# A normalised-adjacency product with residual LayerNorm: first sums into pads, three fewer warm-up matmuls, low parts of strip 1 earlier, tail zeroing on GpSimd

## The chip, the cores and the metric

One core of a Trainium2 chip runs the whole program. The metric is the device time of one execution in microseconds, as the median of several. The engines named below are TensorE (PE, with its weight loads as PEld), VectorE (DVE), ScalarE (ACT), GpSimd (POOL) and SyncE (SP), which here issues nearly all DMAs.

## The reference, cut to what matters

```python
def reference(x, adj):                       # x 1354x512, adj 1354x1354, float32
    def _L0_gnn_ref(x, Coefficient2, A):
        def adjacent_mat(adj):
            adj = adj + jnp.eye(adj.shape[0], dtype=adj.dtype)
            deg = jnp.sum(adj, axis=1)
            dinv = jnp.where(deg > 0, deg ** (-0.5), 0.0).astype(adj.dtype)
            return dinv[:, None] * adj * dinv[None, :]
        adj = adjacent_mat((A_c + A_c.T) * 0.5)
        y = Coefficient2 @ adj
        y = y @ x
        return y
    x = _layernorm(x + _L0_gnn_ref(x, adj, adj), axis=-1)
```

With S = A + A^T + 2I, deg its row sums and dinv = deg^(-1/2), the result is LayerNorm(x + A (dinv S dinv) x), up to constant factors that cancel inside dinv S dinv.

## The kernel before, in words

**Tiling.** The 1354 rows are ten strips of 128 (0 to 9) and a tail of 74 (T = 10). Everything is multiplied as float32 split into a high and a low part (float32r tiles), so each product is three matmuls: high by high, high by low, low by high. The first pass computes u = (dinv S) x for the first 1024 columns of S: for each strip k, eight output tiles m = 0 to 7, each with its own PSUM bank, accumulate w_hi(k) with v_hi(k) (L829), w_hi(k) with v_lo(k) (L833) and w_lo(k) with v_hi(k) (L838). Here w = dinv S and v = x. A second pass does the 330 remaining columns (L777 to L779), a third multiplies A by u (L766 to L768), and the residual and LayerNorm follow tile by tile.

**What makes a strip ready.** Strips come in the order LOADS = 0 to 7, T, 8, 9; d is the place in it. SyncE loads the rows of A (the ring), the rows of A^T (AT) and of x for each d, and each of these has a semaphore. Then:

- GpSimd adds the diagonal into the ring strip (L387, called diag(d) here), waiting for the load alone, and after the sums raises deg to -1/2 (L391, pow(d)). It does diag and pow strictly in turn: diag(d+1) is behind pow(d) in its program.
- VectorE forms the sums A + A^T with their row totals (form_s, L569: one instruction for columns 0 to 1023, one for the last 331). The first one waits for diag(d). The second takes the first one's total in a pad column, so that its own total is deg. Then come mask (L576), the low part of the strip before (w_low(d-1), L614), inverse (dinv, L591), and x_low (v_lo, L583). For d = 0 and 1, w_first (L597) makes the first 256 columns of w_hi on VectorE, to start TensorE early.
- ScalarE makes v_hi (x_high, L454) and w_hi (w_high, L465). For d = 2 w_high has two pieces, columns 0 to 255 and 256 to 1023; TensorE waits for the second ahead of m = 2. w_low(d) waits for all of w_high(d).
- TensorE waits for w_hi, v_lo and w_lo of each strip piece by piece and in the fixed order of strips. Its matmuls are never reordered.

**Strip 0** is summed in four chunks, as its loads come in pieces: columns 128 to 511, 0 to 127 (whose A^T part TensorE transposes at L797), 512 to 1023, and the rest. The first three totals go into the tile sums, one instruction (L551) adds them into a pad of the ring, and the fourth chunk takes them in from there.

**Warming up.** TensorE first runs WARM = 8 matmuls of an identity (L763), the transpose at L797, and WARM2 = 14 more, then goes on to strip 0.

**The tail's operands.** t_hi, t_lo, v_hi[:, T] and v_x are used with all 128 partitions for the tail, and their partitions 96 to 127 are zeroed by VectorE at its very start (L536). TensorE waits for this at the tail of pass 1.

The order of VectorE's work, which the change edits, is this loop:

```python
            for d in range(NT):
                form_s(d)
                mask(d)
                if d >= 2:
                    w_low(d - 1)
                inverse(d)
                if d < 2:
                    w_first(d)
                x_low(d)
                if d == 0:
                    w_low(0)
            w_low(NT - 1)
```

Of the kernel before, what the change touches and what calls it, by code (L numbers as in the profile page):

```python
# [5 lines left out]
def gcn_residual_layernorm_kernel(nc: bass.Bass, x: bass.AP, adj: bass.AP, adjt: bass.AP, out: bass.AP):  # L6
# [8 lines left out]
    ALU = mybir.AluOpType  # L15
    ACT = mybir.ActivationFunctionType

    P = 128
    N, D = x.shape
    NT = (N + P - 1) // P  # L20
    FULL = NT - 1
    T = FULL
# [14 lines left out]
    TW = 1408  # L37
    RP = 384

    NP = N + 2  # L40
    SPLIT = 64
    KH = FULL // 2
    DUP1 = 48
    DUP2 = TAIL - DUP1
    WARM, WARM2 = 8, 14


    LOADS = [0, 1, 2, 3, 4, 5, 6, 7, T, 8, 9]
# [75 lines left out]
    with ctx:  # L124
        def sb(name, shape, dt=fp32):
            return ctx.enter_context(nc.sbuf_tensor(name, shape, dt))

        def sem(name):
            return ctx.enter_context(nc.semaphore(name))
# [3 lines left out]
        v_hi = sb("v_hi", [P, NT, D], f32r)  # L133
# [14 lines left out]
        S2 = sb("S2", [P, FULL, RW + 2])  # L148
        ident2 = sb("ident2", [P, P])
        ident = sb("ident", [P, P])  # L150
        sums = sb("sums", [P, 3])
        deg = sb("deg", [P, NT])
        positive = sb("positive", [P, NT])
        power = sb("power", [P, NT])
# [13 lines left out]
        res_here = [sem(f"res_here{e}") for e in range(NX)]  # L168
        fills = sem("fills")
        zeroed = sem("zeroed")  # L170
        consts = sem("consts")
        diag_done = sem("diag_done")
        block_turned = sem("block_turned")
        block_here = sem("block_here")
        s_done = sem("s_done")
        pad_done = sem("pad_done")
        mask_done = sem("mask_done")
        pow_done = sem("pow_done")
        dinv_done = sem("dinv_done")
# [45 lines left out]
        def words(ap):  # L225
            return ap.bitcast(fp32)
# [139 lines left out]
        @block.gpsimd  # L366
        def _(pool):
            nc.gpsimd.memset(ident2[:], 0.0).then_inc(fills, 1)
            nc.gpsimd.memset(mhalf[:], -0.5).then_inc(fills, 1)
            nc.gpsimd.memset(ident[:], 0.0).then_inc(fills, 1)  # L370
            pool.wait_ge(fills, 3)
            nc.gpsimd.affine_select(out=ident2[:], in_=ident2[:], compare_op=ALU.not_equal, fill=2.0, base=0,
                                    pattern=[[-1, P]], channel_multiplier=1).then_inc(consts, 1)
            nc.gpsimd.affine_select(out=ident[:], in_=ident[:], compare_op=ALU.not_equal, fill=1.0, base=0,
                                    pattern=[[-1, P]], channel_multiplier=1).then_inc(consts, 1)
            pool.wait_ge(consts, 2)
            for d in range(NT):
                k = LOADS[d]
                p, c = rows(k), k * P

                if d == 0:
                    pool.wait_ge(ca_here[0], 16)
                else:
                    pool.wait_ge(a_here[d], 16 if k < FULL else 32)

                eye = ident if d == 0 else ident2
                nc.gpsimd.tensor_tensor(ring_strip(d, p, c, c + p), ring_strip(d, p, c, c + p), eye[:p, :p],  # L387
                                        ALU.add).then_inc(diag_done, 1)

                pool.wait_ge(s_done, s_count(d))  # L390
                nc.gpsimd.tensor_tensor(power[:p, k:k + 1], deg[:p, k:k + 1], mhalf[:p, :],  # L391
                                        ALU.pow).then_inc(pow_done, 1)
            for i in range(NT):
                e = i % 2
                pool.wait_ge(mean_done, i + 1)
                nc.gpsimd.tensor_tensor(rstd[:, e:e + 1], mv[:, e, 1:2], mhalf[:, :],  # L396
                                        ALU.pow).then_inc(rstd_done, 1)
# [133 lines left out]
        @block.vector  # L531
        def _(dve):

            nc.vector.memset(AT[:, :, N:N + 1], 0.0).then_inc(zeroed, 1)
            for tile in (t_hi, t_lo, v_hi[:, T, :], v_x):
                nc.vector.memset(words(tile[96:P, :]), 0.0).then_inc(zeroed, 1)  # L536


            def form_s(d):
                k = LOADS[d]  # L540
                p = rows(k)
                for c, (c0, c1) in enumerate(chunks(d)):
                    if c1 < N:
                        total = sums[:, c:c + 1] if d == 0 else ring_strip(d, p, N, N + 1)
                    else:
                        total = deg[:p, k:k + 1]
                        c1 = N + 1
                        dve.wait_ge(s_done, s_count(d) - 1)
                        if d == 0:

                            nc.vector.tensor_scalar(ring_strip(0, P, N, N + 1), sums[:, 0:1], sums[:, 1:2],  # L551
                                                    sums[:, 2:3], ALU.add, ALU.add).then_inc(pad_done, 1)
                            dve.wait_ge(pad_done, 1)
                            dve.wait_ge(zeroed, 1)
                    other = AT[:p, k, c0:c1]
                    if d == 0:
                        piece = max(0, c - 1)
                        dve.wait_ge(ca_here[piece], 16)
                        dve.wait_ge(ct_here[piece], 32 if piece == 2 else 16)
                        if c == 1:  # L560
                            dve.wait_ge(diag_done, 1)
                            dve.wait_ge(block_turned, 1)
                            other = bank[1][:, 0:P]
                    else:
                        dve.wait_ge(diag_done, d + 1)
                        dve.wait_ge(a_here[d], 16 if k < FULL else 32)
                        dve.wait_ge(at_here[d], 16 if k < FULL else 32)
                    dst = S2[:, k, c0 - SW:c1 - SW] if c0 >= SW and k < FULL else ring_strip(d, p, c0, c1)
                    nc.vector.scalar_tensor_tensor(dst, ring_strip(d, p, c0, c1), 1.0, other, ALU.mult, ALU.add,  # L569
                                                   accum_out=total).then_inc(s_done, 1)  # L570
# [97 lines left out]
            for d in range(NT):  # L668
                form_s(d)
                mask(d)  # L670
                if d >= 2:
                    w_low(d - 1)
                inverse(d)
                if d < 2:
                    w_first(d)
                x_low(d)
                if d == 0:
                    w_low(0)
            w_low(NT - 1)
            dve.wait_ge(dinv_done, NT)  # L680
            for k in range(3):
# [78 lines left out]
        def _(pe):  # L760
# [40 lines left out]
            for n, k in enumerate(PASS1):  # L801
                first, last = n == 0, n == NT - 1
                if k == T:
                    pe.wait_ge(zeroed, 5)
                    pe.wait_ge(x_packed, 64)
                    pe.wait_ge(t_packed, 32)
                    for m in range(G1):
                        ins = packed_product(bank[m][:, :], m * P, P, T, first, last)
                    ins.then_inc(p1_done, 1)
                    continue  # L810
                if last:

                    pe.wait_ge(x_lo_done, loaded(k) + 1)
                    pe.wait_ge(w_hi_done, all_of(hi_pieces, k))
                    pe.wait_ge(w_lo_done, all_of(lo_pieces, k))
                    for m in range(G1):
                        product(bank[m][:, :], slot1(w_hi, k, m * P, m * P + P), slot1(w_lo, k, m * P, m * P + P),
                                v_hi[:, k, :], v_lo[:, k, :], first, last).then_inc(p1_acc, 1)
                    continue

                pe.wait_ge(x_hi_done, loaded(k) + 1)
                for m in range(G1):
                    for c0, c1 in first_pieces(k):
                        if c0 == m * P:
                            pe.wait_ge(w_first_done, count(first_pieces, k, c0))
                    for c0, c1 in hi_pieces(k):
                        if c0 == m * P:
                            pe.wait_ge(w_hi_done, count(hi_pieces, k, c0))
                    nc.tensor.matmul(bank[m][:, :], slot1(w_hi, k, m * P, m * P + P), v_hi[:, k, :],  # L829
                                     start=first, stop=False)  # L830
                pe.wait_ge(x_lo_done, loaded(k) + 1)
                for m in range(G1):
                    nc.tensor.matmul(bank[m][:, :], slot1(w_hi, k, m * P, m * P + P), v_lo[:, k, :],  # L833
                                     start=False, stop=False)
                for c0, c1 in lo_pieces(k):
                    pe.wait_ge(w_lo_done, count(lo_pieces, k, c0))
                    for m in range(c0 // P, c1 // P):
                        ins = nc.tensor.matmul(bank[m][:, :], slot1(w_lo, k, m * P, m * P + P), v_hi[:, k, :],  # L838
                                               start=False, stop=False)
                ins.then_inc(p1_done, 1)  # L840
# [123 lines left out]
```

## Time and profile before

| what | us |
|---|---|
| median of 3 runs | 173.3 (173.01 to 173.56) |
| the profiled execution, its own time | 172.96 |
| its span | 171.2 |
| PE busy | 165.1 (96% of the span) |
| DVE busy | 106.2 (62%) |
| ACT busy | 53.2 (31%) |
| POOL busy | 23.5 (14%) |

The profiled execution lies 0.34 us below the median, and its span leaves out 1.76 us around the first and the last instruction. Busy shares are averages over the three passes; the question of each stretch is which engine TensorE would wait for there. The start of an instruction in a row is counted from the start of the span.

### The profile page before, as it was taken

To read this page: it belongs to the slowest core of one execution; us is meant where nothing else is said; L and a number is where in the kernel's file an instruction comes from. 1 tells how busy PE (TensorE), PEld (TensorE's weight loads), DVE (VectorE), ACT (ScalarE), POOL (GpSimd) and SP (SyncE) were. 2 spreads that over 40 slices of the span, in tenths; PEclk is the share of its full clock that TensorE was granted. 3 is DMA by queue.
4 is the path that set the end of the run, shared out by engine and by line. 5 is a ranking of instruction groups with operands and counts; after the bars stand their busy time and mean duration, and the time that the engine had idled before them with its cause. 6 is when DMAs were issued, how large, how long until landed. Compare 5 with 4: busy or idle time off the path is not lost.

```text
span 171.2 us, 2314 instructions
## 1 busy us (share of the span) xinstructions
PE 165.1 (96%) x849; PEld 145.0 (85%) x849; DVE 106.2 (62%) x208; ACT 53.2 (31%) x76; POOL 23.5 (14%) x42
## 2 busy tenths in 40 slices
PE   6999999999999999999999999999999999999990
PEld 6988888888888888999988888889999988888880
DVE  6798996978998239285146178455312347677542
ACT  2144444434442339282137221111132311110002
POOL 2213431432441000000000011010000001211101
PEclk9999999999999999999999999999999999999999
DMA  5999999999982900003002004311210001441111
GB/s 158 400 413 412 406 407 411 409 244 289 413 235 60 298 0 0 4 13 84 0 0 59 16 0 123 123 61 65 68 56 0 0 4 61 123 123 61 61 65 63
DMA packets 9276, 24.77 MB, mean 145 GB/s; under 512 B 1302, under 2 KB 1814, under 8 KB 9264
## 3 DMA queue, kind: packets, MB, share of 16 engines
q1 hardware_dynamic: 8832, 24.03, 41.1%
q10 hardware_dynamic: 432, 0.58, 1.0%
q8 instruction: 7, 0.11, 0.3%
q14 instruction: 5, 0.04, 0.1%
HBM read 20.32 MB, written 2.88 MB: 136 GB/s over the span
## 4 chain that ended last, share of the span: by engine, by line
PE 96%; DVE 1%; POOL 0%; issue 0%; ACT 0%; POOLq 0%; ACTq 0%
PE bank L766 12%; PE bank L768 12%; PE bank L767 12%; PE bank L829 10%; PE bank L838 10%; PE bank L833 10%; PE bank L779 7%; PE bank L777 7%; PE bank L778 7%; PE bank L763 4%; PE bank L773 2%; PE bank L772 2%; PE bank L789 2%; PE bank L784 1%; PE bank L783 1%
## 5 line engine op out<-in xcount | busy, mean ns | idle before, releaser
L483 ACT ACTIVATE w_hi<-AT 128x640 fp32r<-128x640 f32 (+1 forms) x21 | 15.5, 742 | 42.8 <-PE bank L768 30.9
L766 PE MATMUL bank<-u_hi,w_hi 128*128 128x512 f32 (+1 forms) x65 | 25.3, 389 | 0.0
L768 PE MATMUL bank<-u_hi,w_lo 128*128 128x512 f32 (+1 forms) x65 | 25.1, 386 | 0.0
L767 PE MATMUL bank<-u_lo,w_hi 128*128 128x512 f32 (+1 forms) x65 | 25.1, 386 | 0.0
L637 DVE TENSOR_TENSOR w_lo<-AT,w_hi 128x640 fp32r<-128x640 f32 (+1 forms) x21 | 17.2, 823 | 10.2 <-ACT w_hi L483 10.1
L396 POOL TENSOR_TENSOR rstd<-mv,mhalf 128x1 f32<-128x1 f32 x11 | 6.0, 550 | 109.6 <-DVE mv L657 109.6
L829 PE MATMUL bank<-v_hi,w_hi 128*128 128x512 f32 x72 | 17.9, 391 | 0.0
L838 PE MATMUL bank<-v_hi,w_lo 128*128 128x512 f32 x72 | 17.8, 389 | 0.0
L833 PE MATMUL bank<-v_lo,w_hi 128*128 128x512 f32 x72 | 17.8, 389 | 0.0
L833 PEld LDWEIGHTS bank<-v_lo,w_hi 128*128 128x128 f32 x72 | 13.5, 188 | 2.8
L838 PEld LDWEIGHTS bank<-v_hi,w_lo 128*128 128x128 f32 x72 | 13.5, 188 | 2.9
L829 PEld LDWEIGHTS bank<-v_hi,w_hi 128*128 128x128 f32 x72 | 13.4, 188 | 2.8
L777 PE MATMUL bank<-w_hi,v_hi 128*128 128x330 f32 x48 | 15.0, 312 | 0.0
L778 PE MATMUL bank<-w_lo,v_hi 128*128 128x330 f32 x48 | 15.0, 312 | 0.0
L779 PE MATMUL bank<-w_hi,v_lo 128*128 128x330 f32 x48 | 15.0, 312 | 0.0
L768 PEld LDWEIGHTS bank<-u_hi,w_lo 128*128 128x128 f32 x65 | 12.2, 188 | 2.5
L645 DVE TENSOR_TENSOR xs<-bank,xs 128x512 f32<-128x512 f32 x10 | 6.9, 688 | 11.9 <-PE bank L773 9.7
L766 PEld LDWEIGHTS bank<-u_hi,w_hi 128*128 128x128 f32 x65 | 12.2, 188 | 2.4
L767 PEld LDWEIGHTS bank<-u_lo,w_hi 128*128 128x128 f32 x65 | 12.2, 188 | 2.3
L465 ACT ACTIVATE w_hi<-ring_early,dinv 128x1024 fp32r<-128x1024 f32 (+2 forms) x8 | 8.3, 1044 | 13.1 <-DVE dinv L591 13.1
L621 DVE SCALAR_TENSOR_TENSOR w_lo<-S,dinv,w_hi 128x330 fp32r<-128x330 f32 x10 | 5.4, 560 | 9.2 <-ACT w_hi L470 9.2
L454 ACT ACTIVATE v_hi<-xs 128x512 fp32r<-128x512 f32 (+1 forms) x11 | 6.9, 630 | 11.2 <-DMA xs<-in_x 11.0
(94 smaller groups left out, 292.3 us busy)
## 6 DMA issues: line engine op xcount, KB each, us to landing
AT<-in_adjt SPq DMA_DIRECT2D x9, 677.0 KB, 16.8
xs<-in_x SPq DMA_DIRECT2D x21, 256.0 KB, 4.4
ring_early<-in_adj SPq DMA_DIRECT2D x7, 677.0 KB, 17.2
out<-xs SPq DMA_DIRECT2D x11, 256.0 KB, 2.0
ring_own<-in_adj SPq DMA_DIRECT2D x2, 677.0 KB, 11.3
ring_own<-in_adj SPq DMA_DIRECT2D x2, 256.0 KB, 3.9
t_hi<-t_hi SPq DMA_DIRECT2D x2, 253.9 KB
ring_own<-in_adj SPq DMA_DIRECT2D x1, 338.5 KB
```

What stands on the lines that cost most here:

```text
L465: nc.scalar.activation(slot1(w_hi, k, c0, c1), ring_strip(d, P, c0, c1), ACT.Copy, scale=dinv[:, k:k + 1]).then_inc(w_hi_done, 1)
L483: nc.scalar.activation(at_part(w_hi, n), at_source(n), ACT.Copy).then_inc(h_hi_done, 1)
L637: nc.vector.tensor_tensor(at_part(w_lo, n), at_source(n), words(at_part(w_hi, n)), ALU.subtract).then_inc(h_lo_done, 1)
L766: nc.tensor.matmul(dst, hi, v_high, start=first, stop=False)
L767: nc.tensor.matmul(dst, hi, v_low, start=False, stop=False)
L768: return nc.tensor.matmul(dst, lo, v_high, start=False, stop=last)
L777: nc.tensor.matmul(dst, v_high[:, c], hi, start=first, stop=False)
L778: nc.tensor.matmul(dst, v_high[:, c], lo, start=False, stop=False)
L779: return nc.tensor.matmul(dst, v_low[:, c], hi, start=False, stop=last)
L829: nc.tensor.matmul(bank[m][:, :], slot1(w_hi, k, m * P, m * P + P), v_hi[:, k, :], start=first, stop=False)
L833: nc.tensor.matmul(bank[m][:, :], slot1(w_hi, k, m * P, m * P + P), v_lo[:, k, :], start=False, stop=False)
L838: ins = nc.tensor.matmul(bank[m][:, :], slot1(w_lo, k, m * P, m * P + P), v_hi[:, k, :], start=False, stop=False)
```

## The change

It has four parts. Strip 0's totals of the first two chunks go straight into the ring's two pad columns and that of the third into a pad of AT; the fourth chunk then runs over both pads (332 columns), and the instruction at L551 with its wait is gone. WARM2 is 11 in place of 14. VectorE does w_low(1) right after x_low(1), ahead of form_s(2), and no longer inside strip 2. The four memsets of the tail's operands are taken from the start of VectorE and put on GpSimd behind pow(1), each waiting for the one before by a semaphore.

```diff
--- before.py
+++ after.py
@@ -37,12 +37,13 @@
     TW = 1408
     RP = 384
 
+
     NP = N + 2
     SPLIT = 64
     KH = FULL // 2
     DUP1 = 48
     DUP2 = TAIL - DUP1
-    WARM, WARM2 = 8, 14
+    WARM, WARM2 = 8, 11
 
 
     LOADS = [0, 1, 2, 3, 4, 5, 6, 7, T, 8, 9]
@@ -148,7 +149,6 @@
         S2 = sb("S2", [P, FULL, RW + 2])
         ident2 = sb("ident2", [P, P])
         ident = sb("ident", [P, P])
-        sums = sb("sums", [P, 3])
         deg = sb("deg", [P, NT])
         positive = sb("positive", [P, NT])
         power = sb("power", [P, NT])
@@ -168,12 +168,12 @@
         res_here = [sem(f"res_here{e}") for e in range(NX)]
         fills = sem("fills")
         zeroed = sem("zeroed")
+        tail_zeroed = sem("tail_zeroed")
         consts = sem("consts")
         diag_done = sem("diag_done")
         block_turned = sem("block_turned")
         block_here = sem("block_here")
         s_done = sem("s_done")
-        pad_done = sem("pad_done")
         mask_done = sem("mask_done")
         pow_done = sem("pow_done")
         dinv_done = sem("dinv_done")
@@ -390,6 +390,12 @@
                 pool.wait_ge(s_done, s_count(d))
                 nc.gpsimd.tensor_tensor(power[:p, k:k + 1], deg[:p, k:k + 1], mhalf[:p, :],
                                         ALU.pow).then_inc(pow_done, 1)
+                if d == 1:
+
+                    pool.wait_ge(pow_done, 2)
+                    for n, tile in enumerate((t_hi, t_lo, v_hi[:, T, :], v_x)):
+                        nc.gpsimd.memset(words(tile[96:P, :]), 0.0).then_inc(tail_zeroed, 1)
+                        pool.wait_ge(tail_zeroed, n + 1)
             for i in range(NT):
                 e = i % 2
                 pool.wait_ge(mean_done, i + 1)
@@ -531,27 +537,22 @@
         @block.vector
         def _(dve):
 
-            nc.vector.memset(AT[:, :, N:N + 1], 0.0).then_inc(zeroed, 1)
-            for tile in (t_hi, t_lo, v_hi[:, T, :], v_x):
-                nc.vector.memset(words(tile[96:P, :]), 0.0).then_inc(zeroed, 1)
+            nc.vector.memset(AT[:, :, N:NP], 0.0).then_inc(zeroed, 1)
 
 
             def form_s(d):
                 k = LOADS[d]
                 p = rows(k)
                 for c, (c0, c1) in enumerate(chunks(d)):
-                    if c1 < N:
-                        total = sums[:, c:c + 1] if d == 0 else ring_strip(d, p, N, N + 1)
+                    if d == 0 and c == 2:
+                        dve.wait_ge(zeroed, 1)
+                        total = AT[:, 0, N:N + 1]
+                    elif c1 < N:
+                        total = ring_strip(d, p, N + c, N + c + 1)
                     else:
                         total = deg[:p, k:k + 1]
-                        c1 = N + 1
+                        c1 = N + 2 if d == 0 else N + 1
                         dve.wait_ge(s_done, s_count(d) - 1)
-                        if d == 0:
-
-                            nc.vector.tensor_scalar(ring_strip(0, P, N, N + 1), sums[:, 0:1], sums[:, 1:2],
-                                                    sums[:, 2:3], ALU.add, ALU.add).then_inc(pad_done, 1)
-                            dve.wait_ge(pad_done, 1)
-                            dve.wait_ge(zeroed, 1)
                     other = AT[:p, k, c0:c1]
                     if d == 0:
                         piece = max(0, c - 1)
@@ -668,14 +669,14 @@
             for d in range(NT):
                 form_s(d)
                 mask(d)
-                if d >= 2:
+                if d >= 3:
                     w_low(d - 1)
                 inverse(d)
                 if d < 2:
                     w_first(d)
                 x_low(d)
-                if d == 0:
-                    w_low(0)
+                if d < 2:
+                    w_low(d)
             w_low(NT - 1)
             dve.wait_ge(dinv_done, NT)
             for k in range(3):
@@ -801,7 +802,7 @@
             for n, k in enumerate(PASS1):
                 first, last = n == 0, n == NT - 1
                 if k == T:
-                    pe.wait_ge(zeroed, 5)
+                    pe.wait_ge(tail_zeroed, 4)
                     pe.wait_ge(x_packed, 64)
                     pe.wait_ge(t_packed, 32)
                     for m in range(G1):
```

On **GpSimd** the piece of its program around strips 1 and 2 (a diag, a pow, then what is new, then the diag of strip 2) reads, as a difference:

```order
 L387 TENSOR_TENSOR ring_own<-ring_own,ident 128x128
 L391 TENSOR_TENSOR power<-deg,mhalf 128x1
+L397 MEMSET t_hi 32x1408
+L397 MEMSET t_lo 32x1408
+L397 MEMSET v_hi 32x512
+L397 MEMSET v_x 32x512
 L387 TENSOR_TENSOR ring_early<-ring_early,ident 128x128
 L391 TENSOR_TENSOR power<-deg,mhalf 128x1
```

Four memsets now stand between pow(1) and diag(2).

On **VectorE** the stretch from x_low(1) to x_low(2) was this before (S, deg and positive belong to strip 2, the w_lo row to strip 1):

```order
L583 TENSOR_TENSOR v_lo<-xs,v_hi 128x512
L569 SCALAR_TENSOR_TENSOR ring_early<-ring_early,AT 128x1024
L569 SCALAR_TENSOR_TENSOR S,deg<-ring_early,AT 128x331
L576 TENSOR_SCALAR positive<-deg 128x1
L614 SCALAR_TENSOR_TENSOR w_lo<-ring_own,dinv,w_hi 128x1024
L591 TENSOR_SCALAR dinv<-power,positive 128x1
L583 TENSOR_TENSOR v_lo<-xs,v_hi 128x512
```

and is this in the change:

```order
L584 TENSOR_TENSOR v_lo<-xs,v_hi 128x512
L615 SCALAR_TENSOR_TENSOR w_lo<-ring_own,dinv,w_hi 128x1024
L570 SCALAR_TENSOR_TENSOR ring_early<-ring_early,AT 128x1024
L570 SCALAR_TENSOR_TENSOR S,deg<-ring_early,AT 128x331
L577 TENSOR_SCALAR positive<-deg 128x1
L592 TENSOR_SCALAR dinv<-power,positive 128x1
L584 TENSOR_TENSOR v_lo<-xs,v_hi 128x512
```

The w_lo row of strip 1 moved from behind strip 2's sums to ahead of them.

## Rows read from the trace of the kernel before

**Rows 1.** The page: busy us of each engine, and DMA GB/s in 40 slices.
```profile
PE 165.1 (96%) x849; PEld 145.0 (85%) x849; DVE 106.2 (62%) x208; ACT 53.2 (31%) x76; POOL 23.5 (14%) x42
...
GB/s 158 400 413 412 406 407 411 409 244 289 413 235 60 298 0 0 4 13 84 0 0 59 16 0 123 123 61 65 68 56 0 0 4 61 123 123 61 61 65 63
```
**Rows 2.** Everything TensorE waited for (engine, line, releaser: us, times, longest).
```profile
PE bank L763 <- POOL ident L372: 1.7, 1, 1.7
```
**Rows 3.** Timeline of the start (start us, us, what): warm-up, strip 0.
```profile
1.70 3.78 PE L763 MATMUL bank<-ident 128*128 128x128 f32 x16 [1.70 <-POOL ident L372]
...
6.78 0.27 DVE L551 TENSOR_SCALAR ring_own<-sums 128x1 f32<-128x1 f32 x1
7.09 0.50 DVE L569 SCALAR_TENSOR_TENSOR S<-ring_own,AT 128x331 f32<-128x331 f32 x1
...
8.52 0.48 DVE L597 TENSOR_SCALAR w_hi<-ring_own,dinv 128x128 fp32r<-128x128 f32 x2
...
8.99 1.69 PEld L829 LDWEIGHTS bank<-v_hi,w_hi 128*128 128x128 f32 x8
```
**Rows 4.** The chain of waits, the second warm-up alone.
```profile
5.70 3.57 PE bank L763 x28
```
**Rows 5.** Timeline, strip 1 and GpSimd up to diag(2).
```profile
9.12 0.80 POOL L387 TENSOR_TENSOR ring_own<-ring_own,ident 128x128 f32<-128x128 f32 x1 [0.88 <-DMA ring_own<-in_adj]
...
11.06 1.21 DVE L569 SCALAR_TENSOR_TENSOR ring_own<-ring_own,AT 128x1024 f32<-128x1024 f32 x1
...
11.42 0.63 ACT L454 ACTIVATE v_hi<-xs 128x512 fp32r<-128x512 f32 x1 [1.78 <-DMA xs<-in_x]
...
12.90 0.56 POOL L391 TENSOR_TENSOR power<-deg,mhalf 128x1 f32<-128x1 f32 x1 [2.98 <-DVE S L569]
...
13.42 0.46 POOL L387 TENSOR_TENSOR ring_early<-ring_early,ident 128x128 f32<-128x128 f32 x1
...
13.74 1.12 ACT L465 ACTIVATE w_hi<-ring_own,dinv 128x256 fp32r<-128x256 f32 x2 [1.69 <-DVE dinv L591]
```
**Rows 6.** GpSimd's groups by form in the first 5 us (count, busy, mean ns).
```profile
L368 POOL MEMSET ident<- 128x128 f32 x1 | 0.2, 205 | 0.3 <-POOLq L952 0.3
...
L369 POOL MEMSET mhalf<- 128x1 f32 x1 | 0.1, 99 | 0.0
```
**Rows 7.** Timeline, GpSimd's first instruction behind a wait on its own results.
```profile
1.35 0.29 POOL L372 TENSOR_SCALAR_AFFINE_SELECT ident<-ident 128x128 f32<-128x128 f32 x1 [0.24 <-POOL ident L370]
```
**Rows 8.** Timeline, strips 1 and 2: the sums, w_low(1), w_high(2), and TensorE's loads.
```profile
14.85 1.23 DVE L569 SCALAR_TENSOR_TENSOR ring_early<-ring_early,AT 128x1024 f32<-128x1024 f32 x1
...
16.75 1.28 DVE L614 SCALAR_TENSOR_TENSOR w_lo<-ring_own,dinv,w_hi 128x1024 fp32r<-128x1024 f32 x1
17.22 1.14 POOL L387 TENSOR_TENSOR ring_early<-ring_early,ident 128x128 f32<-128x128 f32 x1
...
18.08 1.71 PEld L838 LDWEIGHTS bank<-v_hi,w_lo 128*128 128x128 f32 x8
...
18.19 1.34 ACT L465 ACTIVATE w_hi<-ring_early,dinv 128x256 fp32r<-128x256 f32 x2 [2.14 <-DVE dinv L591]
18.84 1.23 DVE L569 SCALAR_TENSOR_TENSOR ring_early<-ring_early,AT 128x1024 f32<-128x1024 f32 x1
18.98 2.83 SPq L291 DMA_DIRECT2D xs<-in_x  x1
...
19.83 1.77 PEld L829 LDWEIGHTS bank<-v_hi,w_hi 128*128 128x128 f32 x8
```
**Rows 9.** Timeline, strips 3 to 5: where VectorE again waits for a load.
```profile
22.16 1.15 ACT L465 ACTIVATE w_hi<-ring_early,dinv 128x1024 fp32r<-128x1024 f32 x1 [2.11 <-DVE dinv L591]
...
23.46 1.77 PEld L838 LDWEIGHTS bank<-v_hi,w_lo 128*128 128x128 f32 x8
...
25.27 1.77 PEld L829 LDWEIGHTS bank<-v_hi,w_hi 128*128 128x128 f32 x8
...
28.11 1.23 DVE L569 SCALAR_TENSOR_TENSOR ring_early<-ring_early,AT 128x1024 f32<-128x1024 f32 x1 [1.29 <-DMA AT<-in_adjt]
```
**Rows 10.** Timeline, GpSimd's diag(0).
```profile
4.43 0.46 POOL L387 TENSOR_TENSOR ring_own<-ring_own,ident 128x128 f32<-128x128 f32 x1 [2.53 <-DMA ring_own<-in_adj]
```

## The prediction

> **What bounds the kernel now.** First the busy shares [rows 1]: TensorE is at work in 165.1 of 171.2 us, so nothing shortens the kernel that does not start TensorE's matmuls earlier, remove some, or shorten the end. Then what TensorE waits for [rows 2]: one entry, 1.7 us at the very start, for the identity. After it the matmuls follow each other without a gap, and a strip of pass 1 takes 24 of them in 5.44 us (the loads of two strips start at 19.83 and 25.27 [rows 8, 9]). This has two sides. A start earlier by x is x off the end, if every later operand is there x earlier too; and any operand that comes late is paid in full, since there is no gap in which to catch up. So I read the timelines of the first strips for how much spare time each operand has.
>
> I make the sum against the profiled execution's own 172.96 us and then set it on the median of 173.3; a change carries over one to one. I call no change what is within 0.3%, 172.8 to 173.8, about what a measurement of this kernel can tell.
>
> **Part one and two: strip 0 and the warm-up.** The second warm-up's 14 matmuls leave 28 records in 3.57 us [rows 4], 0.255 us a matmul. Three fewer free TensorE 0.77 us earlier. Strip 0's first load starts at 8.99 [rows 3], while w_first(0) started at 8.52; its two pieces took 0.48, so the first was there near 8.79. Warming up, not data, set 8.99, with about 0.15 to spare once a semaphore has passed. On the data's side L551 goes: 7.09 - 6.78 = 0.31 us off VectorE's chain [rows 3]. The last pieces of strip 0 come in just about then, so I bound this part by 0.24 and 0.31. The start then moves by 0.15 + 0.24 to 0.15 + 0.31, some **0.42 us**; the other 0.35 of the shorter warm-up would have been waiting. That this gives 0.42 at the end needs strips 1 and 2 to be ready as much earlier.
>
> **Strip 1.** form_s(1) started at 11.06 [rows 5], right behind w_low(0). With VectorE 0.24 to 0.31 earlier it is held by its A^T rows. Its A rows came at 9.12 (diag(1) was waiting for the DMA) and its x rows, which are issued last, at 11.42 [rows 5]; x is 256 KB (128 x 512 x 4 bytes) at 400 to 413 GB/s [rows 1], 0.64 us, so A^T was there at about 10.8. So strip 1 moves by 0.24, and pow(1) ends at 12.90 + 0.56 - 0.24 = **13.22**.
>
> **Part four: the memsets on GpSimd.** On VectorE they ran before any load had come, so taking them away there gains nothing but a free engine. On GpSimd they now stand between pow(1) and diag(2), and form_s(2) waits for diag(2). Before, diag(2) started right at the end of pow(1), at 13.42, and took 0.46 [rows 5]. No row shows a long memset on GpSimd. The nearest: 128x128 took 205 ns and 128x1 took 99 ns [rows 6], so 106 ns for 127 further columns, 0.83 ns a column. By that 1408 columns take 0.10 + 1.17 = 1.27 us, 512 take 0.52, and the four 2 x 1.27 + 2 x 0.52 = 3.58 us. Lower bound: no fixed part, 3840 x 0.83 = 3.2. Upper: no fixed part in the 128x128 at all, 205 / 128 = 1.6 ns a column, 6.1 us. I take 3.58, as the 128x1 rows show that the fixed part is real. Each memset, and diag(2), also waits for a semaphore of GpSimd's own: five waits. The nearest row is an idle time of 0.24 us ahead of L372 [rows 7], with other setting up in it; the least would be 0.04 (VectorE between L551's end at 7.05 and 7.09 [rows 3]). I take 0.08 each, 0.4 in all, bounds 0.2 and 1.2. So diag(2) starts at 13.22 + 3.58 + 0.4 = 17.2 and ends at 17.66; form_s(2) starts at **17.7**, where it was 14.85 [rows 8].
>
> **Part three: w_low(1).** It now runs when w_high(1) is done: 13.74 + 1.12 - 0.24 = 14.62 [rows 5], so from about 14.7 to 16.0 (1.28 [rows 8]). Alone it would let form_s(2) start at 16.0. It is hidden in the wait for diag(2). What it is worth: before, w_low(1) ended at 18.03 and TensorE's loads for it began at 18.08 [rows 8]. No spare time at all, so an earlier start would have ended there. Its stall is gone; what is late next is strip 2.
>
> **Strip 2.** In strip 1 no w_low stood between sums and dinv, as now in strip 2: w_high followed the start of form_s by 13.74 - 11.06 = 2.68 [rows 5]. Both pieces of w_high(2) take 1.34 [rows 8]. So its second piece is there at 17.7 + 2.68 + 1.34 = 21.72, and TensorE's load for m = 2 follows at 21.78. Before, that load was the third of eight in 1.81 us from 19.83: 20.28 [rows 8]. It is **1.5 us** later. A matmul's records overlap the one before by some 0.2 us, so up to 0.2 of it may be hidden; I take 1.4. The 0.42 at the start is inside this number: TensorE merely comes earlier to the same wait.
>
> **Behind strip 2.** form_s(3) starts about 21.1 instead of 18.84 [rows 8], and w_low(2), which started 1.90 after form_s(2) before (16.75 - 14.85) and follows form_s(3) likewise, runs 23.0 to 24.3; TensorE wants it at 23.46 + 1.4 = 24.9 [rows 9]. w_high(3) started 3.32 after form_s(3): now 24.4 to 25.6, wanted at 25.27 + 1.4 = 26.7 [rows 9]. So nothing else is late, with 0.6 and 1.1 us to spare, and VectorE's period of 4.1 us against TensorE's 5.44 adds 1.3 a strip. At strip 5 VectorE used to wait 1.29 us for a load [rows 9], so there it makes good half the delay. SP's load of x behind x_low(2) moves from 18.98 to about 21.2, but that issue took 2.83 us because its queue was full [rows 8]; it should end at the same time. If it did not, x for strip 7 has some 20 us of cover.
>
> **Sum.** Nothing at the start (swallowed), +1.4 at strip 2, 0 behind: 172.96 + 1.4 = 174.4 for a profiled execution, **174.7** on the median, 0.8% slower. Bounds: memsets 3.2, waits 0.2 and 0.2 more hidden: +0.6, 173.9. Waits of 0.24 each: +2.2, 175.5.
>
> **Where a rule and the rows are weighed.** diag(0) ran at 4.43 for 0.46 us [rows 10], beside VectorE's memsets. In the change VectorE is free then and starts strip 0's first sums, two inputs from SBUF, at about the same moment. diag(3) took 1.14 us, starting in w_low(1), which ran to 18.03 [rows 8]: it seems to have stood until VectorE was done. The Trainium skill (SBUF — State Buffer, section Who interferes with whom) says that a VectorE instruction with two SBUF inputs contends with a GpSimd instruction that reads SBUF, and not with one that only writes; the row of diag(3) agrees with the first half. By the rule diag(0) may come up to 0.5 us later, which speaks against this change: the 0.3 us of strip 0 would go, strip 1 would be where it was, and the end 0.24 later still, 174.9. By its second half the memsets run freely beside w_low(1). By the bare rows I keep 174.7, since whichever of the two starts first is not shown, and the range holds both.
>
> **Rivals.**
> - The memsets end early enough (chance 0.22): not slower. If pow(1) to diag(2) takes under 2.5 us, diag(2) is done before w_low(1) and form_s(2) starts at 16.0; the load for m = 2 comes at 16.0 + 2.68 + 1.34 + 0.06 = 20.08 against 20.28: 0.2 us faster, 173.1. If w_high's pieces are a little shorter the whole 0.42 comes, 172.9; over 0.3% would need 0.52, more than the start can give, so only 0.05 of this is faster. For it: GpSimd's spans are rough, and only 32 partitions are written. Against: 205 ns against 99, as above; 2.5 us with 0.4 of waits and 0.4 of fixed parts leaves 0.44 ns a column, half of what those rows show.
> - A memset is held for the time of w_low(1), or costs more per column (0.10): +1.28, 176.0. For it: diag(3) was held in that way; against: a memset reads nothing.
> - TensorE's clock falls in the new gap (0.04). The first 16 records took 3.78 us, 0.236 each, against 0.1275 in the second warm-up [rows 3, 4]: half speed for the first 3.8 us, behind an idle start. As long a stretch again would cost 1.9 us, 176.6. Against: the gap is some 1.5 us in a busy engine.
>
> **The numbers.** Forecast 0.64; the rivals 0.22, 0.10 and 0.04. Slower is the forecast, the second and the third, 0.78; within 0.3%, 0.17; faster 0.05. The range takes the forecast's 173.9 to 175.5, down to 172.8 for most of the first rival, up to 176.0 for about half of the second, and leaves out between 1 and 2 in 10.
>
> **What the profile will show.** If right: four MEMSET rows on GpSimd of about 1.27, 1.27, 0.52 and 0.52 us from 13.3; form_s(2) near 17.7, idle before it, released by GpSimd; TensorE idle about 1.2 to 1.9 us in all ahead of L829 of strip 2, as the first new entry among its waits, released by ScalarE's w_hi; strip 0's first load near 8.6; no wait of TensorE behind strip 2. Wrong, if form_s(2) starts by 16.2, if TensorE shows no wait for w_hi, or if PE's waits lie at strip 0 or 3.

## The result and the profile after

The changed kernel takes 175.06 us (median of 5 runs, 175.02 to 175.37) against 173.01 us of the kernel before, a ratio of 1.0119 with a 95% interval of 1.0107 to 1.0131: **2.05 us slower**. The forecast was 174.7 us in a range of 172.8 to 176.0. One execution each of e5, e6 and e7 below (179.24, 341.26 and 179.19 us; e6's is its profiled one) fell in a slow state and is left out of the medians and ratios.

The profiled execution has a span of 173.0 us; over the five runs the span's median is 172.7, where the kernel before has 171.2 to 171.4 as medians of the rounds below. So 1.4 us of the 2.05 lie inside the span. The other 0.6 lie outside it: device time less span is 2.4 us in place of 1.8.

What TensorE waited for, and the heads of the chain that ended last, in the profile after:

```profile
PE bank L830 <- DVE w_hi L598: 1.8, 2, 1.0
PE bank L764 <- POOL ident L372: 1.7, 1, 1.7
PE bank L830 <- ACT w_hi L471: 0.4, 1, 0.4
```

Before, there was the wait for the identity alone [rows 2]. Three waits are new: two for VectorE's w_first (strips 0 and 1), one for ScalarE's w_hi at strip 2. The timeline (start us, us, what) shows how they come about:

```profile
4.47 0.45 POOL L387 TENSOR_TENSOR ring_own<-ring_own,ident 128x128 f32<-128x128 f32 x1 [2.59 <-DMA ring_own<-in_adj]
4.64 0.71 DVE L570 SCALAR_TENSOR_TENSOR ring_own<-ring_own,AT 128x384 f32<-128x384 f32 x1 [3.75 <-DMA AT<-in_adjt]
...
7.00 0.50 DVE L570 SCALAR_TENSOR_TENSOR S<-ring_own,AT 128x332 f32<-128x332 f32 x1 [0.41 <-DMA AT<-in_adjt]
...
8.83 1.66 PEld L830 LDWEIGHTS bank<-v_hi,w_hi 128*128 128x128 f32 x8 [1.19 <-ACT v_hi L460]
...
9.58 0.64 POOL L387 TENSOR_TENSOR ring_own<-ring_own,ident 128x128 f32<-128x128 f32 x1 [1.44 <-DMA ring_own<-in_adj]
...
13.16 0.55 POOL L391 TENSOR_TENSOR power<-deg,mhalf 128x1 f32<-128x1 f32 x1 [2.94 <-DVE S L570]
...
13.77 1.27 POOL L397 MEMSET t_hi<- 32x1408 f32 x1
...
14.00 1.20 DVE L598 TENSOR_SCALAR w_hi<-ring_own,dinv 128x256 fp32r<-128x256 f32 x1
...
15.10 1.31 POOL L397 MEMSET t_lo<- 32x1408 f32 x1
...
15.31 1.68 PEld L830 LDWEIGHTS bank<-v_hi,w_hi 128*128 128x128 f32 x8 [1.19 <-issue]
...
15.71 1.27 DVE L615 SCALAR_TENSOR_TENSOR w_lo<-ring_own,dinv,w_hi 128x1024 fp32r<-128x1024 f32 x1
...
16.47 0.52 POOL L397 MEMSET v_hi<- 32x512 f32 x1
...
17.05 0.52 POOL L397 MEMSET v_x<- 32x512 f32 x1
...
17.65 0.46 POOL L387 TENSOR_TENSOR ring_early<-ring_early,ident 128x128 f32<-128x128 f32 x1
18.14 1.23 DVE L570 SCALAR_TENSOR_TENSOR ring_early<-ring_early,AT 128x1024 f32<-128x1024 f32 x1 [1.15 <-POOL ring_early L387]
...
20.83 1.34 ACT L471 ACTIVATE w_hi<-ring_early,dinv 128x256 fp32r<-128x256 f32 x2 [4.36 <-DVE dinv L592]
...
22.22 1.23 PEld L830 LDWEIGHTS bank<-v_hi,w_hi 128*128 128x128 f32 x6 [0.47 <-ACT w_hi L471]
...
27.13 1.77 PEld L830 LDWEIGHTS bank<-v_hi,w_hi 128*128 128x128 f32 x8
```

Read it from the bottom. Strip 3's loads start at 27.13 where they started at 25.27 [rows 9], and 1.8 us is also what the span grew by. The loads of strip 2 for m = 2 and on start at 22.22 against 20.28 [rows 8]. They follow w_hi of strip 2 (20.83 to 22.17), that follows the sums, and the sums begin at 18.14 because diag(2) was done at 18.11. VectorE had been idle for 1.15 us. diag(2) stands behind four memsets, 13.77 to 17.57. At strip 1, w_first took 1.20 us where it took 0.35 before:

```profile
13.74 0.35 DVE L597 TENSOR_SCALAR w_hi<-ring_own,dinv 128x256 fp32r<-128x256 f32 x1
```

This execution had strip 1's rows of A at 9.58, later than the 8.9 to 9.3 of the other profiles here, and is 0.3 us longer than the median span.

### The profile page after: what moved, and what is told of

It is laid out like the page before. It is cut to its first block, busy times and chain, and to the rows that moved or that the text cites. A ratio compares the mean times of both kernels' runs of the same rounds, so it can differ in the third digit from the quotient of the medians.

```text
span 173.0 us, 2301 instructions
## 1 busy us (share of the span) xinstructions
PE 164.7 (95%) x843; PEld 143.5 (83%) x843; DVE 103.6 (60%) x203; ACT 52.8 (31%) x76; POOL 26.8 (15%) x46
## 4 chain that ended last, share of the span: by engine, by line
PE 85%; DMA 4%; POOL 3%; issue 2%; DVE 2%; SPq 2%; ACT 1%; DVEq 0%; ACTq 0%; POOLq 0%
PE bank L767 12%; PE bank L769 12%; PE bank L768 12%; PE bank L830 8%; PE bank L834 7%; PE bank L839 7%; PE bank L780 7%; PE bank L779 7%; PE bank L778 7%; DMA AT<-in_adjt 4%; PE bank L774 2%; PE bank L773 2%; PE bank L790 2%; POOL t_lo L397 1%; POOL t_hi L397 1%
## 5 line engine op out<-in xcount | busy, mean ns | idle before, releaser
L830 PE MATMUL bank<-v_hi,w_hi 128*128 128x512 f32 x72 | 18.4, 395 | 2.3 <-DVE w_hi L598 1.8
L391 POOL TENSOR_TENSOR power<-deg,mhalf 128x1 f32<-128x1 f32 (+1 forms) x11 | 6.0, 549 | 27.2 <-DVE S L570 24.4
```

## The experiments

Each kernel was timed in five rounds beside the kernel before. Unless said otherwise they start from the changed kernel. A version can have more executions than rounds.

| kernel | us | ratio to before (95%) | median span | outside the span |
|---|---|---|---|---|
| before | 173.0 to 173.2 | | 171.2 to 171.4 | 1.8 |
| the change | 175.06 | 1.0119 (1.0107 to 1.0131) | 172.7 | 2.4 |
| e1, memsets on VectorE | 173.23 | 1.0009 (0.9998 to 1.0019) | 171.3 | 1.9 |
| e2, memsets behind pow(7) | 174.76 | 1.0093 (1.0064 to 1.0123) | 172.3 | 2.4 |
| e3, before with GpSimd memsets | 177.19 | 1.0225 (1.0191 to 1.0259) | 175.05 | 2.2 |
| e4, one memset behind pow(1) | 174.23 | 1.0077 (1.0057 to 1.0098) | 171.7 | 2.6 |
| e5, memsets wait for w_first(1) | 175.59 | 1.0163 (1.0127 to 1.0199) | 173.2 | 2.4 |
| e6, warm-up of 14 | 175.02 | 1.0105 (1.0087 to 1.0122) | 172.6 | 2.4 |
| e7, w_low(1) back | 177.00 | 1.0236 (1.0198 to 1.0274) | 174.5 | 2.4 |
| e8, tiny memsets on GpSimd | 173.53 | 1.0023 (1.0009 to 1.0036) | 171.45 | 2.05 |
| e9, tiny memsets on VectorE | 175.14 | 1.0102 (1.0088 to 1.0116) | 173.0 | 2.1 |
| e10, A^T of strip 0 by ScalarE | 173.39 | 1.0006 (0.9995 to 1.0018) | 171.4 | 2.0 |
| e11, memsets in GpSimd's first gaps | 173.51 | 1.0021 (1.0001 to 1.0040) | 171.05 | 2.4 |
| e12, e10 and tiny memsets | 173.13 | 0.9993 (0.9983 to 1.0002) | 171.1 | 2.0 |

### Is it the memsets, and is it their place?

**e1** leaves them on VectorE.

```diff
+            for tile in (t_hi, t_lo, v_hi[:, T, :], v_x):
+                nc.vector.memset(words(tile[96:P, :]), 0.0).then_inc(tail_zeroed, 1)
...
-                if d == 1:
-                    pool.wait_ge(pow_done, 2)
...
```

> The change without its fourth part: the memsets stay at VectorE's start. Theory 1 (the GpSimd memsets in front of diag(2) cost it all): form_s(2) starts right behind w_low(1), near 16.0 to 16.4, TensorE waits for nothing at strip 1, at most 0.2 us at strip 2; 172.6 to 173.1, ratio to before 0.998 to 1.000. Rival (the later loads of strip 1, seen in the profile of the change, come from the other three parts and are what costs): TensorE still waits at strips 1 and 2, 173.6 or more.

173.23 us, 0.1 above what was expected and not clear of the kernel before. The later rows of strip 1 were not there (9.05), so they are no product of the other parts. The fourth part holds the whole loss, 1.4 us inside the span and 0.5 outside. In the profile TensorE starts strips 0, 1 and 2 0.24 to 0.28 us earlier than before (PEld rows, start us):

```profile
8.75 1.69 PEld L826 LDWEIGHTS bank<-v_hi,w_hi 128*128 128x128 f32 x8 [0.61 <-issue]
...
14.11 1.77 PEld L826 LDWEIGHTS bank<-v_hi,w_hi 128*128 128x128 f32 x8
...
19.55 1.80 PEld L826 LDWEIGHTS bank<-v_hi,w_hi 128*128 128x128 f32 x8
```

The lead is kept to the last store, issued at 168.50 against 168.76, and yet both spans are 171.2 us: the end of the span came 0.26 us later behind it in this execution. No time is gained: the median spans are 171.3 and 171.2 us in these rounds. Why the lead is not seen in them stays open.

**e2** keeps them on GpSimd, six strips later.

```diff
-                if d == 1:
+                if d == 7:
...
-                    pool.wait_ge(pow_done, 2)
+                    pool.wait_ge(pow_done, 8)
```

> The memsets stay on GpSimd but behind pow(7) in place of pow(1). Theory 1 (their place costs, not their engine): same time as with the memsets on VectorE, 172.6 to 173.1; diag(8) comes some 4 us late, which strip 8's spare time covers. Rival (GpSimd is the wrong engine for them anywhere: diag of the next strip is late and TensorE waits there): 174 or more, with a wait of TensorE in strip T or 8.

A miss: 174.76 us (173.89 to 175.43). By its profile GpSimd's memsets run from 40.77, and diag(8) is late once more:

```profile
44.99 1.22 DVE L570 SCALAR_TENSOR_TENSOR ring_own<-ring_own,AT 74x1024 f32<-74x1024 f32 x1 [2.77 <-POOL ring_own L387]
```

VectorE stood 2.77 us for it, and TensorE 1.5 us for w_hi of strip 8, at 54.14. I had taken the spare time to grow by 1.3 us a strip; but from strip 5 on VectorE waits for loads, and it does not grow there. The rival's form holds (the next diag is late), its reason not, as e11 shows.

**e11** puts three memsets ahead of diag(0) and t_lo behind it, in stretches in which GpSimd waited for loads and sums.

```diff
+            for n, tile in enumerate((t_hi, v_hi[:, T, :], v_x)):
+                nc.gpsimd.memset(words(tile[96:P, :]), 0.0).then_inc(tail_zeroed, 1)
+                pool.wait_ge(tail_zeroed, n + 1)
             for d in range(NT):
...
+                if d == 0:
+                    pool.wait_ge(diag_done, 1)
+                    nc.gpsimd.memset(words(t_lo[96:P, :]), 0.0).then_inc(tail_zeroed, 1)
+                    pool.wait_ge(tail_zeroed, 4)
```

> The memsets on GpSimd, but before pow(0): three ahead of diag(0), while it would wait for the first load, and t_lo behind diag(0), while it would wait for strip 0's sums. Theory 1 (the place costs, not the engine): no wait of TensorE at strips 1 and 2, span 171.2 to 171.5 as with the memsets on VectorE; with 2.4 outside the span 173.6 to 173.9, with 1.9 there 173.2. Rival (GpSimd is too slow for the gaps, 2.5 us each): diag(0) is late and strip 0 with it, span 171.8 or more.

The span is 171.05 us, 0.3 below that of before in the same rounds, and TensorE waits for nothing behind the identity. So GpSimd can do this work at no cost inside the span; the place behind pow(1) costs. The total is 173.51 against 173.22, as 2.4 us lie outside.

### The lock at strip 1

**e4** leaves only t_hi's memset behind pow(1), the others behind pow(7).

```diff
-                if d == 1:
+                if d in (1, 7):
...
```

> Only the first memset (t_hi, 1.27 us) is behind pow(1), the three others behind pow(7). diag(2) then ends near 15.6, before w_low(1). Theory 2 (the lock: w_first(1), 0.35 us before and 1.20 us in the change, stands while GpSimd's memset writes): w_first(1) still takes about 1.2 us, TensorE waits 0.8 to 1.0 us for it at strip 1, and w_low(1) and form_s(2) are 0.8 late; 173.7 to 174.0. Rival (only diag(2) matters, the long w_first(1) is hidden): 172.6 to 173.1, as with no memset at this place.

174.23 us. diag(2) ended at 15.74, w_low(1) only at 16.83, so diag(2) set nothing; still:

```profile
13.41 1.27 POOL L396 MEMSET t_hi<- 32x1408 f32 x1
13.63 1.20 DVE L597 TENSOR_SCALAR w_hi<-ring_own,dinv 128x256 fp32r<-128x256 f32 x1
```

w_first(1) ended at 14.83, 0.15 us behind the memset's 14.68, and TensorE began strip 1 at 14.94 in place of 14.11 (e1). Theory 2 holds in its mechanism, a second one, which delays strip 1 by 0.8 us. In the span it cost 0.4 (171.7 against 171.3). Another 0.7 us is again outside, and puts the total above the 173.7 to 174.0 of theory 2. Every profile shows the same: w_first(1) took 1.19 or 1.20 us in the six with a long memset beside it (the change, e3, e4, e6, e7, e9) and ended 0.14 to 0.16 us behind that memset, and it took 0.35 us in the eight others.

**e5** starts the memsets behind w_first(1).

```diff
-                    pool.wait_ge(pow_done, 2)
+                    pool.wait_ge(w_first_done, 3)
```

> The change with one wait more: GpSimd's memsets start when w_first(1) is done, and no longer lock it. Theory 1 (the end is set by diag(2) alone, the wait at strip 1 is swallowed): w_first(1) takes 0.35 us again and TensorE's wait at strip 1 goes, but the memsets and diag(2) are 0.4 to 0.6 us later, so TensorE waits more at strip 2 and the time rises: 175.4 to 175.7. Rival (the lock at strip 1 adds to the end): 0.8 us off, 174.3.

175.59 us, as theory 1 has it. w_first(1) is back at 0.35 us (13.50 to 13.85) and strip 1 starts at 14.11. The memsets start at 13.91, diag(2) at 17.75, the loads for m = 2 at 22.32, where TensorE is still late. So in the change the lock is swallowed by the wait for diag(2), and removing it by a wait makes things worse.

### The other parts inside the change

**e6** has `WARM2 = 14` again.

> The change with the long warming up (14) put back. Theory 1: strip 0 starts 0.15 to 0.25 us later, which the wait at strip 2 swallows; 175.0 to 175.2, the time of the change. Rival (the shorter warm-up leaves a gap that costs, by the clock or otherwise): 174.6 or less.

175.02 us, the change's own time: whatever the start gives is swallowed at strip 2.

**e7** has w_low(1) back inside strip 2, and **e3** is the kernel before with the fourth part alone.

```diff
-                if d >= 3:
+                if d >= 2:
                     w_low(d - 1)
...
-                if d < 2:
-                    w_low(d)
+                if d == 0:
+                    w_low(0)
```

> The change with its third part undone: w_low(1) again inside strip 2. Theory 1: w_low(1) ends near 21.0, 2.3 us behind what TensorE wants even with strip 1 held by the lock, as with the memsets alone; 176.3 to 177.9. Rival (the move is worth nothing here, since form_s(2) waits for diag(2) anyway): 175.1.

e3, against the kernel before:

```diff
-            for tile in (t_hi, t_lo, v_hi[:, T, :], v_x):
-                nc.vector.memset(words(tile[96:P, :]), 0.0).then_inc(zeroed, 1)
...
+                if d == 1:
+                    pool.wait_ge(pow_done, 2)
...
```

> The kernel before with the fourth part alone. Theory 1: diag(2) is 3.9 us late, form_s(2) starts near 17.7 to 18.1 in place of 14.85, and here w_low(1) is behind it: it ends near 21.0, where TensorE wants it at 18.1 (or 0.8 later if strip 1 is held by the late w_first(1)): 2.8 to 3.2 us slower than before, 175.8 to 176.3, so more than with all four parts. Rival (the delay is the same 2.0 with or without the move of w_low(1)): 175.0.

177.00 and 177.19 us. But the runs of each fall into two groups. e3's spans are 174.1 to 174.4 in three runs, 2.9 to 3.2 above before's 171.2 and near the 2.8 to 3.2 worked out, and 175.7 to 175.8 in three. Of all six executions of e7, three have 174.0 to 174.5 and three 175.6 to 176.0. Within the change, then, the third part is worth 1.3 to 1.8 us in the span (172.7 against the first group), and 2.9 to 3.3 us against the second: it keeps w_low(1) out of the wait for diag(2). The long ones show a lower mean granted clock, 0.987 to 0.990 against 0.996 and more. The windows of e7's profiled execution (us; busy and count of PE, PEld, DVE, ACT, POOL; granted clock; DMA) say where:

```profile
18.00:20.00 2.00, 0.90 (x4) 0.40 (x3) 1.93 (x6) 0.00 (x0) 0.35 (x1) 1.00 1.06 412
20.00:22.00 2.00, 0.97 (x2) 0.83 (x3) 2.00 (x4) 0.86 (x2) 1.29 (x2) 0.71 0.99 401
22.00:24.00 2.00, 2.00 (x6) 1.56 (x5) 1.93 (x6) 0.99 (x2) 0.39 (x1) 0.50 1.06 421
24.00:26.00 2.00, 2.00 (x9) 1.61 (x9) 2.00 (x4) 0.93 (x1) 1.23 (x2) 0.93 1.00 404
```

and so does its row for w_lo's loads behind the gap:

```profile
21.03 3.06 PEld L839 LDWEIGHTS bank<-v_hi,w_lo 128*128 128x128 f32 x8 [2.55 <-DVE w_lo L615]
```

After 2.55 us without a load the granted clock fell to 0.50, the lower level (1.2 GHz), and eight loads took 3.06 us where they take 1.77. In e3's profile the gap was 2.60 us; the first eight loads behind it still took 1.81 us and the next eight 3.19. This is my third rival, seen where the gap is longer: it costs 1.6 to 1.7 us, near the 1.9 estimated, in half the executions. Two of e5's six have the long span too (174.9 and 175.0 against 173.1 to 173.3), at mean granted clocks of 0.985 and 0.984; the gap of 2.04 us is from its profile, one in which the clock held. None of the change's five shows it; the gaps in its profile are 1.19, 1.19 and 0.82 us.

### The time outside the span

**e8** is e1 with four one-column memsets on GpSimd behind pow(1); **e9** is the change with four at VectorE's start.

```diff
+                if d == 1:
+                    pool.wait_ge(pow_done, 2)
+                    for n in range(4):
+                        nc.gpsimd.memset(scratch[:, n:n + 1], 0.0).then_inc(tiny, 1)
+                        pool.wait_ge(tiny, n + 1)
```

> The change with its memsets on VectorE, and four memsets of one column into a tile of their own on GpSimd behind pow(1), each with its wait. They take some 0.7 us in all, so diag(2) is still done before w_low(1). For the 0.6 us by which the time outside the span grew in the three kernels with the long memsets on GpSimd and the other three parts: theory 3 (GpSimd's longer program costs it, whatever the memsets do): spans as with the memsets on VectorE, 171.2 to 171.6, but 2.4 to 2.6 us outside the span in place of 1.9; 173.7 to 174.0. Rival (the long memsets themselves or the late strip 2 cost it): 1.9 outside, 173.2.

```diff
             nc.vector.memset(AT[:, :, N:NP], 0.0).then_inc(zeroed, 1)
+            for n in range(4):
+                nc.vector.memset(scratch[:, n:n + 1], 0.0).then_inc(tiny, 1)
```

> The change, with four memsets of one column into a tile of their own at VectorE's start, where its four long ones stood. Everything about strips 1 and 2 should be as in the change (span 172.5 to 173.0). For the time outside the span (1.8 us before, 2.4 in the change, 2.1 with GpSimd's memsets alone, 1.9 to 2.05 with memsets at VectorE's start): theory 4 (it goes with instructions taken from VectorE's program or its start): 1.9 to 2.1 outside, 174.7. Rival: 2.4, 175.1.

e8: 2.05 outside, 0.16 more than e1. GpSimd's longer program alone does not make 2.4. Its four rows of 0.61 us in all also price a memset's wait for the one before at 0.05. e9: 2.1 outside, 0.3 less than the change and as theory 4 has it, but the span is 0.3 longer and the total the same. In e9's profile the span ends 2.8 us behind the issue of the last store (170.13); that stretch is 2.7 or 2.8 us in e1, e8 and e10 too, and 2.4 in all other profiles. What sets it stays open. So neither theory 3 nor theory 4 explains the total. What goes with the part outside, in most of the profiles, is the number of transfers of the two instruction queues that lie inside the span. The page of the change:

```profile
q8 instruction: 6, 0.10, 0.2%
q14 instruction: 4, 0.03, 0.1%
```

Ten, with 2.4 us outside; likewise in e2, e4, e5, e7 and e11 (2.4 to 2.6). Twelve before (1.8), eleven in e1, e3, e8, e9, e10 and e12 (1.9 to 2.2). But e6 has eleven as well (7 and 4), with 2.4 outside, so the sum alone does not order the kernels. The count of q14 does: it is 5 in before, e1, e8, e9, e10 and e12 (1.8 to 2.1 us outside) and 4 in all the others (2.2 to 2.6). It goes with the length of VectorE's program, 207 to 211 instructions by the pages of the first six and 203 or 204 in the others. e9 is the one test of that: four more instructions on VectorE, a fifth transfer, 0.3 us less outside. That a missing transfer comes ahead of the span and delays its start is what I take from this; it was not shown.

### Towards a faster version

**e10** is e1 with `CUT = 1354`: ScalarE issues all of strip 0's A^T, where SyncE issued the last 84 columns. **e12** adds e9's four tiny memsets.

> The change with its memsets on VectorE, and the last 84 columns of strip 0's A^T rows issued by ScalarE together with the 246 before them, where SyncE issued them fourth. With the memsets on VectorE TensorE waits 0.4 us for strip 0, whose last chunk waits for these rows until 7.0. Theory: they land by 6.7, strip 0 starts up to 0.3 us earlier and SyncE's later loads 0.45 earlier: 172.7 to 173.0, faster than before by 0.1 to 0.3 us. Rival (the last rows are held by the DMA engines, not by their issue): 173.2, as without it.

> The kernel with memsets on VectorE and all of strip 0's A^T issued by ScalarE, plus four memsets of one column at VectorE's start, as in the last test. Theory 4 (VectorE's program, longer again than before's, takes back the 0.2 to 0.3 us outside the span without adding to the span): 1.8 outside, span 171.2 to 171.4, 173.0 to 173.2, equal to before or 0.1 faster. Rival (what leaves the outside comes back in the span, as in the last test, where 0.3 less outside stood beside 0.3 more span): the sum stays at 173.4.

e10: in its profile the last chunk's sums start at 6.78 and strip 0 at 8.61, 0.14 us ahead of e1. The time is 173.39 us, no gain and a miss. e12: 173.13 us, as theory 4 had it, at a ratio of 0.9993 (0.9983 to 1.0002), not clear of no change; but 2.0 us lie outside where theory 4 had 1.8, and only four of its 12 executions are at 1.74 to 1.79. No version beats the kernel before.

## Why the prediction held, and where it did not

**Strip 2, the term that carries the sum: right.** pow(1) to diag(2) was forecast as 3.98 us and was 3.94 (13.71 to 17.65). The memsets were to take 1.27, 1.27, 0.52 and 0.52; they took 1.27, 1.31, 0.52 and 0.52. From the start of the sums to the load for m = 2 it was 4.08, as forecast. In the profile of the change all of this began 0.49 us late, at a pow(1) that ended at 13.71 and not 13.22, so that this load came 1.94 us later than before and not 1.5. In e9's profile, where the same four memsets stand, pow(1) ended at 13.25, the sums began at 17.69 (forecast 17.7) and the load came at 21.76 (forecast 21.78). +1.4 in the span is what the medians show (172.7 against 171.3).

**"A change carries over one to one": wrong, and the term that was missing.** The sum took the 1.76 us outside the span as fixed. They became 2.4, and 0.6 of the 2.05 us came from there. The forecast of 1.4 for the total was too small by this much. That 174.7 still came within 0.4 of 175.06 is in part luck: it was set on 173.3, the median of three runs, and the kernel before measured 173.01 beside the change, from where the same step gives 174.4.

**Strip 1: wrong.** I held it to be ready 0.24 us earlier. In the change TensorE waited there, since w_first(1) stood locked behind the memset. Of the two halves of the rule that I quoted, the one on write-only GpSimd instructions beside two-input sums held: w_low(1) took 1.27 us beside a memset of 1.31. I had not asked what else VectorE runs at that time. w_first(1) is a tensor_scalar, 256 columns in 0.35 us beside nothing, and 1.20 us beside a memset, ending 0.16 us after it (15.20 and 15.04). The Trainium skill (SBUF — State Buffer, Who interferes with whom) says that a VectorE instruction in a two-port mode and GpSimd lock each other out for a whole instruction, whichever comes second, and names tensor_scalar among those that can; e4 and e5 agree (1.20 and 0.35 us). In the change its price is swallowed, as VectorE and TensorE both wait for diag(2) behind it; it was 0.4 us in the span where diag(2) was early (e4).

**The start: half the size.** 0.42 us was forecast. Strip 0's loads started 0.16 us earlier in the change, 0.24 in e1. The last chunk now waits for its A^T rows until 7.00 in place of 7.09, so 0.22 of L551's 0.31 us became waiting. That the start is swallowed was right (e6). TensorE's wait at strip 0 was longer than the 0.35 us foreseen, 1.03, as the warm-up ended 1.43 us earlier (7.83 against 9.26) and not 0.77: its 22 records took 0.119 us each where the 28 before took 0.135. In e1 the wait was 0.4. A wait at strip 0 was named as a sign of being wrong; it came, and changed nothing behind strip 2. Nor was w_hi at strip 2 the first new wait, as two for w_first precede it.

**diag(0).** It kept its 0.45 us; VectorE's first chunk took 0.71 in place of 0.56. The one that was held was VectorE's, ahead of the transpose it had to wait for anyway, so the rule's case against the change cost nothing.

**Behind strip 2: right.** The next sums began at 21.45 (forecast 21.1) and w_low(2) ran from 23.32 to 24.59, ahead of the loads at 25.32 that need it; TensorE waits for nothing there.

**Part three:** forecast as hidden behind diag(2), with the old stall taken away; e7 puts 1.3 to 1.8 us on it inside the change, 2.9 to 3.3 with the fallen clock. That it gains anything without the memsets is not shown: e1, with the first three parts, is no faster than before.

**The rivals.** Memsets early enough: no, 3.94 us against the 2.5 it asked for. A memset held by w_low(1): no, 1.31 us. The clock: not in the change, but seen in e3 and e7, whose profiles have gaps of 2.60 and 2.55 us, and by mean clock and span in two executions of e5.

## What to carry to other kernels

Work that is moved to an idle engine goes in front of whatever that engine does next: ask who waits for that instruction, not how busy the engine is. Here 3.9 us of memsets on an engine busy for 14% stood ahead of 0.46 us of work that everything waited for, while two gaps earlier in the same program took them at no cost inside the span (e11). And ask of each instruction that now runs beside them, not only of the long ones, whether one can hold the other, as the first memset held w_first(1).

## What the runs showed of the hardware

- GpSimd's float32 memset took 0.10 us and 0.83 ns a column, over 32 partitions as over 128: 1408 columns 1.27, 512 columns 0.52. A wait for its own result added 0.05 to 0.08.
- A 256-column tensor_scalar on VectorE went from 0.35 to 1.20 us beside a 1408-column memset into another tile, and ended 0.14 to 0.16 us behind it. A two-input sum beside such memsets kept its 1.27 us.
- TensorE's granted clock fell to the lower level behind gaps of 2.55 and 2.60 us in the profiles of e7 and e3. By span and mean clock it did so in 8 of the 18 executions of e3, e5 and e7 (gap in e5's profile 2.04 us), for 1.6 to 1.8 us a time, and in none of the change's five, with gaps of up to 1.2 us.
- The time outside the span differed between versions, 1.8 to 2.6 us, though not much within one: e11 has a span of 171.05 us with 2.4 outside (11 of 12 executions 2.35 to 2.49), before 171.4 with 1.8. Single executions went up to 4.1.
